# Two key/value units of the second cross-attention placed ahead of the last two x transposes

### What is the reference?

```python
# q from x, k and v from the context; 32 query heads, 8 key/value heads, 128 wide
q = rmsnorm(x @ q_proj_w.T, q_norm_w)
k = rmsnorm(ctx @ k_proj_w.T, k_norm_w)
v = ctx @ v_proj_w.T
p = softmax(q @ k.T / sqrt(128) + mask)
x = layernorm(x + (p @ v) @ o_proj_w.T)
```

### What was edited?

The first two units of `xattn1` leave that stage's lists for TensorE and VectorE and are placed in the tail of `attn1`, ahead of the transposes of x tiles 6 and 7. They write banks 0 and 1, so each waits for the x tile that used its bank before (tiles 4 and 5), and tiles 6 and 7 are transposed into banks 2 and 4. The splits of weight chunks 0 and 1 are placed between the roots of the layer norm on GpSimd, behind those of tiles 2 and 4. The DMA queue starts the weight loads of `xattn1` when all splits and score evictions of `attn1` are done, and no more at `stage_end`. The wait for all of x is moved to unit 4. The functions of one unit and of one split are moved out of their parent functions so that both stages can call them.

```diff
+        def late_bank(st, t):
+            return pb[2 * (t % 2) + 2] if st.name == "attn1" else pb[t % 2]
...
         def sp_attention(sp, st):
-            if st.before:
+            if st.name == "xattn1":
+                for name in ("w_ready", "wo_ready", "s_out"):
+                    sp.wait_ge(*st.at(name, 0))
+            elif st.before:
                 sp.wait_ge(*stage_end(st.before))
...
+        def pe_unit(pe, st, i, u):
...
+            if st.name == "xattn1" and isinstance(i, int) and (i, u) == (0, 4):
+                pe.wait_ge(xt_ready, 8 * 3)
...
                     if kind == "U_":
-                        unit(j, n)
+                        if not (st.name == "xattn1" and isinstance(j, int) and j == 0 and n < 2):
+                            pe_unit(pe, st, j, n)
...
-            if st.name != "attn0":
+            if st.name == "attn1":
                 pe.wait_ge(const_set, 2)
-                pe.wait_ge(xt_ready, 8 * (2 if st.name == "attn1" else 3))
-            if st.rms:
-                pe.wait_ge(fs["c"], 4)
+                pe.wait_ge(xt_ready, 8 * 2)
...
+            if st.name == "attn1":
+                pe.wait_ge(const_set, 2)
+                pe.wait_ge(fs["c"], 4)
+                for u in range(2):
+                    pe.wait_ge(xt_ready, 8 * XT_NORMS["attn1"] + NT - 3 + u)
+                    pe_unit(pe, stages[2], 0, u)
             if st.name != "attn0":
-                pe_transpose_tile(pe, st.name, NT - 2, pb[0], st.unit_read(NKV, -1))
+                pe_transpose_tile(pe, st.name, NT - 2, late_bank(st, NT - 2), st.unit_read(NKV, -1))
...
             dve_normalise(dve, st.name, NT - 1, xtile(NT - 1), xtile(NT - 1))
...
+            if st.name == "attn1":
+                for u in range(2):
+                    dve_unit(dve, stages[2], 0, u)
             if st.name != "attn0":
-                dve_transpose_tile(dve, st.name, NT - 2, pb[0])
+                dve_transpose_tile(dve, st.name, NT - 2, late_bank(st, NT - 2))
...
         def pool_attention(pool, st):
-            if st.before:
-                pool.wait_ge(*stage_end(st.before))
-            for c in range(2):
-                split_chunk(0, c)
+            if st.name != "xattn1":
+                if st.before:
+                    pool.wait_ge(*stage_end(st.before))
+                for c in range(2):
+                    pool_split_chunk(pool, st, 0, c)
...
             for t in range(NT):
                 pool_norm_root(pool, st.name, t)
+                if st.name == "attn1" and t in (2, 4):
+                    pool.wait_ge(*stages[2].at("proj_done", 0))
+                    pool_split_chunk(pool, stages[2], 0, t // 2 - 1)
```

More of the change, by code:

```diff
@@ L495, in sp_attention @@
             step(NKV - 1, False)
-        def pe_attention(pe, st):
[L499 to L521, removed]
@@ new lines, in pe_unit @@
+        def pe_unit(pe, st, i, u):
+            kind, g, n = st.units[u]
+            c = st.chunk_of(u)
+            if n == 0:
+                st.need(pe, "w_ready", 6 * i + c + 1)
+            if not (isinstance(i, int) and i == 0 and u < 2):
+                wait(pe, *st.unit_read(i, u - 2))
+            if st.name == "xattn1" and isinstance(i, int) and (i, u) == (0, 4):
+                pe.wait_ge(xt_ready, 8 * 3)
+            bank = pb[u % 2]
+            w = lambda k: (wh[:, c, k, :], wl[:, c, k, :])
+            if kind != "kv":
+                cols = slice(n * HALF, (n + 1) * HALF)
+                for k in range(KT):
+                    if st.name == "attn0" and isinstance(i, int) and u < 2 and k % 2 == 0:
+                        pe.wait_ge(x0_ready, 2 * u + k // 2 + 1)
+                    last = mm3(bank[:, :], w(k), (xTh[:, k, cols], xTl[:, k, cols]), k == 0, k == KT - 1)
+            else:
+                for m in range(2):
+                    t = 2 * n + m
+                    for k in range(KT):
+                        last = mm3(bank[:, 2 * m * HD:2 * (m + 1) * HD],
+                                   (cTh[:, k, t * P:(t + 1) * P], cTl[:, k, t * P:(t + 1) * P]),
+                                   (wh[:, 0:2, k, :], wl[:, 0:2, k, :]), k == 0, k == KT - 1)
+            last.then_inc(A["proj_done"], 1)
@@ L650, in pe_attention @@
             if st.name != "attn0":
-                pe_transpose_tile(pe, st.name, NT - 1, pb[1], st.unit_read(NKV, -1))
+                pe_transpose_tile(pe, st.name, NT - 1, late_bank(st, NT - 1), st.unit_read(NKV, -1))
         def act_attention(act, st):
@@ L738, in act_attention @@
             if st.name != "attn0":
-                act_transpose_tile(act, st.name, NT - 2, pb[0])
+                act_transpose_tile(act, st.name, NT - 2, late_bank(st, NT - 2))
             if st.name == "xattn1":
@@ L743, in act_attention, with dve_unit @@
             if st.name != "attn0":
-                act_transpose_tile(act, st.name, NT - 1, pb[1])
-        def dve_attention(dve, st):
[L748 to L756, removed]
+                act_transpose_tile(act, st.name, NT - 1, late_bank(st, NT - 1))
+        def dve_unit(dve, st, i, u):
+            kind, g, n = st.units[u]
+            bank = pb[u % 2]
+            if kind == "kv":
+                st.need(dve, "proj_done", 12 * i + u + 1)
+                st.need(dve, "v_ready", 2 * (i - 1) + n // 2 + 1)
+                kv = bank[:, :].rearrange("p (t c d) -> p t c d", t=2, c=2)
+                nc.vector.tensor_copy(kst[:, 2 * n:2 * n + 2, :], kv[:, :, 0, :])
+                nc.vector.tensor_copy(vst[:, 2 * n:2 * n + 2, :], kv[:, :, 1, :]).then_inc(A["kv_free"], 1)
+        def dve_attention(dve, st):
             def k_mean_square(i, n):
@@ L820, in run @@
                     if kind == "U_":
-                        unit(j, n)
+                        if not (st.name == "xattn1" and isinstance(j, int) and j == 0 and n < 2):
+                            dve_unit(dve, st, j, n)
                         if st.rms and 1 <= n < 5:
@@ L901, in dve_attention, with pool_split_chunk @@
             if st.name != "attn0":
-                dve_transpose_tile(dve, st.name, NT - 1, pb[1])
-        def pool_attention(pool, st):
[L906 to L915, removed]
+                dve_transpose_tile(dve, st.name, NT - 1, late_bank(st, NT - 1))
+        def pool_split_chunk(pool, st, i, c):
+            slot = c if c < 5 else 4
+            pool.wait_ge(ld_w[c], 16 * (NKV * st.index + i + 1))
+            st.need(pool, "proj_done", 12 * (i - 1) + st.last_unit_of(c) + 1)
+            src = raw[:, slot, :]
+            hi, lo = (w[:, c].rearrange("p k n -> p (k n)") for w in (wh, wl))
+            carry_waits(pool, pool_passed)
+            nc.gpsimd.tensor_scalar(hi, src, 1.0, 0.0, ALU.mult, ALU.add).then_inc(A["w_hi"], 1)
+            st.need(pool, "w_hi", 6 * i + c + 1)
+            nc.gpsimd.tensor_tensor(lo, src, f32(hi), ALU.subtract).then_inc(A["w_ready"], 1)
+        def pool_attention(pool, st):
             def split_v(i, n):
@@ L952, in step @@
                     if more:
-                        split_chunk(i + 1, 0)
-                        split_chunk(i + 1, 1)
+                        pool_split_chunk(pool, st, i + 1, 0)
+                        pool_split_chunk(pool, st, i + 1, 1)
                     split_v(i, 0)
@@ L960, in step @@
                     if more:
-                        split_chunk(i + 1, 2)
+                        pool_split_chunk(pool, st, i + 1, 2)
                     normalise(i, 1)
@@ L964, in step @@
                     if more:
-                        split_chunk(i + 1, 3)
-                        split_chunk(i + 1, 4)
+                        pool_split_chunk(pool, st, i + 1, 3)
+                        pool_split_chunk(pool, st, i + 1, 4)
                     q_root(i, 3)
                     if more:
-                        split_chunk(i + 1, 5)
+                        pool_split_chunk(pool, st, i + 1, 5)
                 else:
@@ L981, in step @@
                         for c in range(2, 6):
-                            split_chunk(i + 1, c)
-            if st.before:
-                pool.wait_ge(*stage_end(st.before))
-            for c in range(2):
-                split_chunk(0, c)
+                            pool_split_chunk(pool, st, i + 1, c)
+            if st.name != "xattn1":
[3 more added lines that the diff above has]
+                    pool_split_chunk(pool, st, 0, c)
             if not st.before:
```

### What did one profiled run look like?

How to read it: one execution, slowest core, us unless ns; L and a number is a source line. 1 busy time by engine, 2 the same in 40 slices (tenths; PEclk the granted TensorE clock), 3 DMA queues, 4 the chain that set the end, 5 groups by cost and what they waited for, 6 DMA issues and landing times.

```text
span 2416.1 us, 34601 instructions
## 1 busy us (share of the span) xinstructions
PE 2332.2 (97%) x12594; PEld 1878.0 (78%) x12594; DVE 1149.3 (48%) x1956; ACT 779.5 (32%) x1475; POOL 753.2 (31%) x709
## 2 busy tenths in 40 slices
PE   8999999997999989998999999999899999999999
PEld 6888888875555557886788888887788888888877
DVE  3444434447677633434444444445345444544456
ACT  2222222223677731222322222322132233223321
POOL 4122122202343335444222222211443333333233
PEclk9999999998999999999999999999899999999989
DMA  3111111000000123211111111110111011101000
GB/s 142 44 40 35 39 43 43 26 28 9 18 14 16 64 70 122 104 52 54 45 45 28 36 39 44 36 32 1 58 44 36 23 35 39 39 17 35 27 32 36
DMA packets 51427, 102.09 MB, mean 42 GB/s; under 512 B 8593, under 2 KB 11153, under 8 KB 50833
## 3 DMA queue, kind: packets, MB, share of 16 engines
q1 hardware_dynamic: 51344, 100.97, 12.8%
HBM read 98.85 MB, written 2.10 MB: 42 GB/s over the span
## 4 chain that ended last, share of the span: by engine, by line
PE 86%; issue 6%; DVE 3%; POOL 3%; ACT 1%; DMA 1%; SPq 0%; POOLq 0%; DVEq 0%; ACTq 0%
PE banks L261 20%; PE banks L263 19%; PE banks L262 19%; PE banks L532 7%; PE banks L585 4%; PE banks L1171 2%; PE banks L1155 2%; PE banks L544 2%; PE banks L572 2%; PE banks L1137 1%; POOL f_wl L1582 1%; PE banks L1144 1%; PE banks L1107 1%; PE banks L1123 1%; POOL f_il L1590 1%
## 5 line engine op out<-in xcount | busy, mean ns | idle before, releaser
L261 PE MATMUL banks<-xTh,wh 128*128 128x512 f32 x1024 | 421.4, 412 | 9.0 <-DVE xTl L1858 7.4
L263 PE MATMUL banks<-xTh,wl 128*128 128x512 f32 x1024 | 405.6, 396 | 0.0
L262 PE MATMUL banks<-xTl,wh 128*128 128x512 f32 x1024 | 404.1, 395 | 0.0
L261 PE MATMUL banks<-woh,oth 128*128 128x512 f32 x768 | 317.9, 414 | 1.0 <-DVE X L848 0.7
L848 DVE TENSOR_TENSOR X<-banks,X 128x512 f32<-128x512 f32 x192 | 132.6, 691 | 381.1 <-PE banks L263 381.1
L262 PE MATMUL banks<-wol,oth 128*128 128x512 f32 x768 | 306.1, 399 | 0.0
L263 PE MATMUL banks<-woh,otl 128*128 128x512 f32 x768 | 305.0, 397 | 0.0
L929 POOL TENSOR_TENSOR sc_sb<-sc_sb,rs 128x512 f32<-128x512 f32 x96 | 100.0, 1046 | 654.0 <-DVE rs L815 654.0
L672 ACT ACTIVATE q_sb<-banks 128x512 f32<-128x512 f32 x192 | 114.5, 596 | 420.4 <-PE banks L263 420.4
L261 PEld LDWEIGHTS banks<-xTh,wh 128*128 128x128 f32 x1024 | 195.8, 191 | 49.4 <-issue 9.2
L263 PEld LDWEIGHTS banks<-xTh,wl 128*128 128x128 f32 x1024 | 194.9, 190 | 44.9
(11 more groups left out here) (209 smaller groups left out, 4041.6 us busy)
## 6 DMA issues: line engine op xcount, KB each, us to landing
raw<-in_a_in SPq DMA_DIRECT2D x144, 256.0 KB, 2.7
raw<-in_a_out SPq DMA_DIRECT2D x96, 256.0 KB, 2.6
f_q<-in_f_q SPq DMA_DIRECT2D x21, 512.0 KB, 4.2
f_s<-in_f_s SPq DMA_DIRECT2D x21, 512.0 KB, 5.2
X<-in_x SPq DMA_DIRECT2D x1, 2048.0 KB, 10.5
x_craw<-in_ctx SPq DMA_DIRECT2D x8, 256.0 KB, 2.6
x_ct<-in_ctxT_pair SPq DMA_DIRECT2D x16, 128.0 KB, 2.0
f_c<-in_ctxT SPq DMA_DIRECT2D x2, 1024.0 KB, 5.2
```

What stands on the lines that cost most here:

```text
L261: nc.tensor.matmul(out, w_hi, x_hi, start=start, stop=False)
L262: nc.tensor.matmul(out, w_hi, x_lo, start=False, stop=False)
L263: return nc.tensor.matmul(out, w_lo, x_hi, start=False, stop=stop)
```

### How fast was the old version?

| what | before |
|---|---|
| median of three runs | 2420.13 us (2418.02 to 2422.52) |
| the profiled execution's own time | 2417.93 us |
| its span | 2416.1 us |
| TensorE matmul busy | 2332.2 us (97%) |
| VectorE busy | 1149.3 us (48%) |
| GpSimd busy | 753.2 us (31%) |
| VectorE busy from 1680 to 1699 us | 16.77 of 19.00 us |
| granted TensorE clock from 1680 to 1699 us | 1.00 |
| granted TensorE clock from 1699 to 1707.4 us | 0.81 |

### What was expected?

TensorE was taken to bound the kernel: 7.4 us of idle time plus about 2.0 us of slow clock make 9.4 us, less 0.6 us lost, so 2420.1 - 8.8 = 2411.3 us, range 2408.3 to 2414.6.

### Did it help?

Change in run time: -0.33%.

| | before | after |
|---|---|---|
| median of 20 runs | 2420.56 us (2416.25 to 2424.0) | 2412.31 us (2404.53 to 2423.73) |
| the profiled execution's own time | 2417.93 us | 2407.95 us |
| its span | 2416.1 us | 2406.1 us |
| TensorE matmul busy | 2332.2 us (97%) | 2328.8 us (97%) |

The ratio after to before is 0.9967, with a 95% interval from 0.9957 to 0.9976: faster by 8.0 us, between 5.8 and 10.4 us. These medians are of 20 runs each, where three stood above; the 20 runs spread over 7.8 us before and 19.2 us after.

What follows compares the result with a forecast made beforehand.

Steps and rivals of the forecast that it cites:

- The idle time: Between second self-attention and second cross-attention, TensorE's 8.56 us pause, less 1.2 us of transposes: 7.4 us removed.
- gave 0.6 us back at the key transpose: At the first key transpose, which waits for GpSimd's roots: 0.6 us lost, so it comes 8.8 us earlier.
- The clock: In the first key/value unit of the second cross-attention: 4.8 us at clock 0.50 becomes 2.8, about 2.0 us removed.
- the 8.8 us of the sum: Whole kernel: 9.4 us removed at the seam, 0.6 us lost at the key transpose, 8.8 us saved.
- The chain behind weight chunk 5: GpSimd's splits of chunks 2 to 5, then the key roots: moves by only 6.1 us, key transpose near 1714.6.
- from there on everything is as before: After the first key transpose of the second cross-attention: no further change in time to the end.
- The rival of the prediction: In the tail, GpSimd's early splits slow VectorE or delay roots, stalling TensorE: about 2423 us; chance of slower 0.02.

### Why was the prediction right, and where one step missed?

**The main cause.** The kernel is 8.0 us faster because TensorE, which bounds it, no longer stands idle or runs at the low clock between the second self-attention and the second cross-attention. From the transpose of x tile 5 to the first key transpose (below, the seam) it took 25.07 us before and takes 16.33 us after, 8.74 us less. With 40 matmuls that nothing reads added there, 9.4 us of work, which brought the seam back to 24.68 us and left all else of the change in place, the kernel took 1.0001 times the time of the kernel before (0.9987 to 1.0014). That run is not free of doubt, since added matmuls may cost time elsewhere as well; the trace is the firmer ground. The profiled spans differ by 10.0 us: 8.7 us is the seam, 1.6 us lies behind the first sums of squares of the queries, and what stands ahead of the seam and between the two is 0.3 us longer after.

**The idle time: right.** The prediction took 7.4 us of pauses as removed, and gave 0.6 us back at the key transpose. TensorE's pauses before, at the transposes of tiles 6 and 7, were

```profile
1700.83 0.66 PE L349 MATMUL banks<-ident,X 128*128 128x128 f32 x4 [1.93 <-DVE X L341]
1701.89 0.66 PE L349 MATMUL banks<-ident,X 128*128 128x128 f32 x4 [0.40 <-DVE X L341]
```

With the 4.92 us ahead of the first unit they are 7.25 us, and after there is only one of 0.61 us: 6.6 us less. Both halves of the change are needed for it. With the early loads and splits alone the seam was 3.35 us shorter and the kernel 3.4 us faster (ratio 0.9986). With the new order alone there was one pause of 8.58 us, and the seam was 1.96 us longer.

**The clock: right in kind, 2.0 us predicted, 1.57 us measured.** Before, the granted clock stood at 0.50 from 1707.4 to 1710 us, which is 1.2 in place of 2.4 GHz, and at 0.74 to 1712 us (the seventh number of each row):

```profile
1710.00:1712.00 2.00, 2.00 (x15) 2.00 (x15) 0.00 (x0) 0.00 (x0) 1.92 (x3) 0.74 0.00 0
```

With matmuls that nothing reads in the pauses of the kernel before, it stayed at 1.00, and the first two units took 6.03 us in place of 7.60 us. The prediction's 2.0 us came from 4.8 us for the first unit, counted from its start to VectorE's copy behind its end, against 2.8 us for the second, counted from copy to copy. TensorE's own time for the first unit's 24 matmuls was 4.52 us before and 2.95 us after, again 1.57 us. The Trainium skill (TensorE: Matmul & The Clock Gate, "HAM oscillation — how this bites in real kernels") counts the cost of the low clock as half the time spent in it. By that rule the rows above, with 2.6 us at 0.50 and about 1 us more in the next two, would give an estimate of 1.8 us, near the 1.57 us of the run.

**The rest, and some luck.** Idle time and clock make 8.2 of the 8.74 us. The trace has the other 0.5 us at the transposes of tiles 5 to 7, for which the prediction had no term: they held TensorE for 1.92 us with a pause behind each, and for 1.14 us with a matmul close behind, which is 0.8 us less; about 0.25 us of it is lost again in the units behind them, up to the pause ahead of the key transpose. No run isolates this. So the 8.8 us of the sum met the 8.74 us of the trace partly because the clock was taken too large and this was left out.

**Short pauses were followed by the low clock too.** With the units placed behind the transposes, TensorE paused for only 1.94 and 0.63 us, and the granted clock over the next 4.6 us was 0.63 all the same. The new order is therefore worth 3.74 us of seam over early weights with the units last: about 2.0 us of idle time and 1.5 us of a slower first unit. The prediction didn't separate these.

**The chain behind weight chunk 5: right.** The prediction said that GpSimd's root for the keys, behind the split of chunk 5, would become what the key transpose waits for, and that the transpose would come at 1714.6. It came at 1714.92. VectorE waited 3.71 us for that root. The split of chunk 5 began 5.4 us earlier in place of 6.1 us: chunk 2 began at 1701.45 and not 1701.2, and the wait for the load of chunk 5 was 3.15 us and not 2.78 us.

**What missed: "from there on everything is as before".** It was not. The two query units between the first and the second sums of squares took 9.83 us at a mean clock of 0.83 before, and 11.41 us at 0.70 after: 1.6 us given back, with the same pause of 1.41 us ahead of them. It is no fixed cost of the change: in eight kernels, all with that pause, the stretch took from 8.18 to 11.41 us, and in three that hold all or a part of the change about 8.2 us. The rows are windows of the kernel before and the kernel after:

```profile
1728.57:1738.40 9.83, 9.14 (x41) 7.35 (x41) 0.17 (x1) 1.74 (x4) 2.46 (x2) 0.83 0.06 24
```

```profile
1720.18:1731.59 11.41, 10.72 (x40) 8.65 (x41) 0.17 (x1) 1.74 (x4) 3.56 (x4) 0.70 0.11 29
```

In the steps that follow, the same work took from 76.9 to 81.8 us a step, by the mean clock (1.00 down to 0.93). From the first sums of squares to the end the profiled executions of eight kernels took between 684.4 and 698.4 us, and nearly all of that spread lies in six such steps: together they took 471.5 to 485.6 us. For the kernels before and after that last part was 687.5 and 685.9 us, with 474.7 and 471.5 us in the six steps. That the sum of 8.8 us still came out near 8.0 us needed this part to differ little between these two kernels, for which the prediction gave no reason, and that is luck as well; only one profiled execution of each shows it.

**The rival of the prediction** was that GpSimd's early splits delay the roots and stall the tail. The root behind the second split still waited 0.44 us for VectorE, and VectorE was busy for 16.77 of 19.00 us there both before and after. It did not occur.

**What stays open.** In three kernels the whole time did not follow the seam: with the units behind the transposes the seam gave 5.0 us and the kernel about 1 us; with the order alone it lost 2.0 us and the kernel 8 us; with matmuls that nothing reads in the pauses of the kernel before it gave 1.35 us and the kernel lost 3.6 us. For the first two the profiled executions have the missing time in later steps at a lower clock (698.4 and 695.0 us for the part that took 687.5 us before), though the first of them was the slowest of its kernel. For the third the profiled execution doesn't, but the six of its eleven runs that took 2426.18 to 2429.97 us had a mean clock of 0.967 to 0.969, against 0.972 in its two fastest. The same goes for the kernel after, with 0.975 at 2404.53 us and 0.966 at 2423.73 us. Whether the time at which a stage begins decides those stretches, or the added matmuls, or chance, was not shown: 22 matmuls that nothing reads, added to the kernel after, made the seam 4.27 us longer and gave a ratio to the kernel before of 0.9993 (0.9979 to 1.0007), which fits each.

### What carries over to other kernels?

At a seam between stages, look for the engine that bounds the kernel and for work of the next stage that needs nothing of the last one's result: here two units that read only the context. Both conditions must be met together, the operands prepared early on an engine with gaps, and the work placed ahead of whatever still waits; either half alone brought less than half of the gain or nothing. Count a pause of TensorE with the low clock behind it (here 1.57 us behind 7.25 us of pauses), and judge such a change by the time between two fixed events around it, since the whole time carries several microseconds that belong to other places.

### What did the runs show of the hardware?

- Pauses of 1.94 and 0.63 us, with 0.66 us of transposes between them, were followed by a mean granted clock of 0.63 over 4.6 us; a pause of 1.41 us ahead of 16 matmuls of one column and the two query units was followed by a mean of 0.83 over 9.83 us in the kernel before and 0.70 over 11.41 us in the kernel after. In the eight kernels that stretch, with the same program order and the same pause, took from 8.18 to 11.41 us.
- A step of the last attention took 77.1 us at a clock of 1.00 and 81.8 us at 0.93, with TensorE busy for over 99.9% of a window of 77 us in both. The busy share does not show this difference; the granted clock and the count of matmuls in the window do (489 against 460).
- 28 matmuls of 512 columns with no reader, 8 and 20 of them in two pauses, kept the clock at 1.00, and yet that kernel was 0.15% slower. Filling a pause was no gain by itself here.
